# A fused graph layer: the copy of M1 first in a group, counts loaded later, T3 and T4 ahead of further gathers

**Trace summary.** One profiled execution on the slowest core, in us unless ns is written; L12 is line 12 of the kernel. 1 busy time (PEld: TensorE's weight loads), 2 busy tenths in 40 slices (PEclk: granted clock), 3 DMA queues, 4 the chain that ended last, 5 costly groups with the idle time before them and its releaser, 6 DMA issues.

```text
span 2987.9 us, 64726 instructions
## 1 busy us (share of the span) xinstructions
PE 2541.7 (85%) x15279; PEld 2312.5 (77%) x15280; DVE 1963.0 (66%) x3645; ACT 1792.6 (60%) x3333; POOL 1048.6 (35%) x1386
## 2 busy tenths in 40 slices
PE   4788888888988888888888888888888888888887
PEld 3777787777878787787877878778787787777876
DVE  5667777777777666666666666566666666666665
ACT  3455656665665655666656666566665666666655
POOL 5333434333343333333233333333333333333232
PEclk9899999999989999999999999999999999999999
DMA  5344434434343434333343333433434334333342
GB/s 148 114 128 134 143 132 143 138 127 154 116 147 117 142 120 140 115 131 128 125 140 119 127 137 116 140 126 121 146 109 137 126 126 140 112 134 128 125 140 86
DMA packets 200957, 386.87 MB, mean 129 GB/s; under 512 B 56232, under 2 KB 56232, under 8 KB 200896
## 3 DMA queue, kind: packets, MB, share of 16 engines
q1 hardware_dynamic: 125856, 207.98, 20.4%
q10 hardware_dynamic: 52096, 103.45, 9.2%
q0 software_dynamic: 22960, 74.96, 8.9%
HBM read 284.23 MB, written 102.83 MB: 130 GB/s over the span
## 4 chain that ended last, share of the span: by engine, by line
PE 61%; issue 10%; DVE 9%; ACT 9%; ACTq 9%; DVEq 1%; DMA 1%; SPq 0%; POOL 0%; POOLq 0%
PE ps_c L1004 27%; PE ps_g L1004 26%; PE ps_hT L1004 7%; ACTq L287 5%; ACT rows L634 5%; DVE raw L855 2%; ACT ps_hT L559 2%; DVE raw L852 2%; DVE rows L896 2%; ACT ps_c L590 2%; ACTq L642 1%; DVE side_more_lo L832 1%; DVEq L278 1%; ACTq L262 0%; DMA side_more_gath<-in_x,side_more_rec 0%
## 5 line engine op out<-in xcount | busy, mean ns | idle before, releaser
L1004 PE MATMUL ps_c<-op_hi,w_hi 128*128 128x256 f32 x2744 | 860.7, 314 | 390.7 <-ACT ps_c L590 356.6
L1004 PEld LDWEIGHTS ps_c<-op_hi,w_hi 128*128 128x128 f32 x2744 | 597.5, 218 | 429.9 <-ACT ps_c L590 371.7
L1004 PE MATMUL ps_c<-op_lo,w_hi 128*128 128x256 f32 x2744 | 843.8, 308 | 0.0
L1004 PE MATMUL ps_c<-op_hi,w_lo 128*128 128x256 f32 x2744 | 841.3, 307 | 0.0
L1004 PE MATMUL ps_g<-w_hi,hid_hi 128*128 128x512 f32 x1564 | 621.7, 398 | 1.5 <-DVE hid_lo L866 1.5
L1004 PE MATMUL ps_g<-w_hi,hid_lo 128*128 128x512 f32 x1564 | 615.4, 393 | 0.0
L1004 PE MATMUL ps_g<-w_lo,hid_hi 128*128 128x512 f32 x1564 | 614.2, 393 | 0.0
L1004 PEld LDWEIGHTS ps_c<-op_lo,w_hi 128*128 128x128 f32 x2744 | 600.6, 219 | 11.4
L1004 PEld LDWEIGHTS ps_c<-op_hi,w_lo 128*128 128x128 f32 x2744 | 600.7, 219 | 0.0
L896 DVE SCALAR_TENSOR_TENSOR rows<-ps_g,rows 128x512 f32 (+1 forms) x391 | 270.3, 691 | 315.1 <-PE ps_g L1004 203.5
L468 POOL TENSOR_TENSOR inv_std<-var_eps,minus_half 128x4 f32<-128x4 f32 x98 | 102.4, 1045 | 1009.6 <-DVE var_eps L915 1009.6
(11 more groups left out here) (103 smaller groups left out, 3776.2 us busy)
## 6 DMA issues: line engine op xcount, KB each, us to landing
xT_in<-in_xT SPq DMA_DIRECT2D x196, 512.0 KB, 4.7
rows<-in_x SPq DMA_DIRECT2D x97, 1024.0 KB, 5.3
out<-rows ACTq DMA_DIRECT2D x97, 1024.0 KB, 4.7
side_base_rec<-by_dst SPq DMA_DIRECT2D x196, 1.0 KB, 2.8
side_base_gath<-in_x,side_base_rec POOLq DMA_INDIRECT x196, 3.6
side_more_rec<-by_dst SPq DMA_DIRECT2D x91, 1.0 KB, 1.7
side_more_gath<-in_x,side_more_rec POOLq DMA_INDIRECT x91, 3.9
rows<-in_W SPq DMA_DIRECT2D x1, 1024.0 KB, 6.1
```

Of the source, the lines that this page charges most:

```text
L1004: return nc.tensor.matmul(out_, a, b, start=start, stop=stop, skip_group_check=True)
```

**Old kernel.**

- median of 3 runs: 2990.79 us (2983.06 to 2993.63)
- the profiled execution: 2989.64 us, span 2987.9 us
- busy: PE, PEld: 2541.7 us (85%), 2312.5 us (77%)
- busy: DVE, ACT, POOL: 1963.0 us (66%), 1792.6 us (60%), 1048.6 us (35%)
- mean granted TensorE clock: 0.917
- chain that ended last: PE 61%, issue 10%, DVE 9%, ACT 9%, ACTq 9%

**Reference program.**

```python
def layer(x, edge_index, W1, b1, W2, b2):
    src, dst = (edge_index[0], edge_index[1])
    agg = jax.ops.segment_sum(x[src], dst, num_segments=N_NODES)
    h = x + agg
    h = jax.nn.relu(h @ W1 + b1)
    h = h @ W2 + b2
    return jax.nn.relu(h)
x = _layernorm(x + layer(x, edge_index, W1, b1, W2, b2), axis=-1)
```

**Change tried.** ScalarE: seed_y is the first work of a group. The seed of side 0 for the next group moves from the end of the group before to just behind it; T3 and T4 are split at two separate places, around the hidden block C11; the loads of the counts and the splits of gathered windows come later, side 1's base window behind C21. VectorE: it loads the counts after keeping M5 and places the windows of side 0 after the hidden block C11, those of side 1 after the layer-norm statistics. GpSimd: it loads the counts ahead of the norm factors, gathers the two base windows, forms T3 and T4, gathers the further windows, and then takes the low parts of T3 and T4. TensorE and SyncE are as before.

```diff
             def round_(g, factors=True):
+                gather_rest(g, further_windows(pool, g))
+                n = further_windows(pool, g + 1)
                 if factors:
                     norm_factors(g - 2, FULL)
-                gather_rest(g)
-                gather_first(g + 1)
+                gather_base(g + 1)
                 last_sums(g)
+                gather_more(g + 1, n)
+                last_remainders(g)
...
-            def drain_third(g):
-                act.wait_ge(t3_ready, g + 1)
-                nc.scalar.copy(op_hi[:, T3], r11).then_inc(op_hi_ready, 1)
-                act.wait_ge(t4_ready, g + 1)
-                nc.scalar.copy(op_hi[:, T4], r21).then_inc(op_hi_ready, 1)
+            def drain_third(g, ready, b, r):
+                act.wait_ge(ready, g + 1)
+                nc.scalar.copy(op_hi[:, b], r).then_inc(op_hi_ready, 1)
...
             def body(g, shape, then, after, first_group=False):
-                if then:
-                    n = further_windows(act, g + 1)
                 seed_y(g)
+                if then:
+                    seed_hT(0, g + 1)
+                drain_third(g, t3_ready, T3, r11)
+                hidden(g, C11)
+                seed_z(g)
+                drain_third(g, t4_ready, T4, r21)
+                if then:
+                    split_hi(sides[0].base, g + 1)
                 if not first_group:
                     seed_g2(g, 0)
                 if then:
-                    first_windows(0, g + 1, n)
-                drain_third(g)
-                hidden(g, C11)
-                seed_z(g)
-                if then:
-                    first_windows(1, g + 1, n)
+                    n = further_windows(act, g + 1)
+                    first_further_windows(0, g + 1, n)
                 hidden(g, C12)
                 hidden(g, C22)
                 hidden(g, C21)
                 if not first_group:
                     seed_g2(g, 1)
                 if then:
+                    split_hi(sides[1].base, g + 1)
+                    first_further_windows(1, g + 1, n)
                     rest_further(act, 0, g + 1, n, split_hi)
                     drain_first(g + 1)
                     seed_hT(1, g + 1)
                 seed_g2(g, 2)
+                if then:
+                    rest_further(act, 1, g + 1, n, split_hi)
                 if not first_group:
                     normalise(g - 1, FULL, (0, 1))
                 if shape[1] == TILES:
                     seed_g2(g, 3)
                 if then:
-                    rest_further(act, 1, g + 1, n, split_hi)
                     drain_second(g + 1)
-                if after:
-                    seed_hT(0, g + 2)
...
             def body(g, shape, then, after, first_group=False):
-                if then:
-                    n = further_windows(dve, g + 1)
                 if not first_group:
                     residual(g - 1, FULL, 2)
                     statistics(g - 1, FULL, 2)
+                keep_m5(g)
+                if then:
+                    n = further_windows(dve, g + 1)
+                hidden(g, C11)
                 if then:
                     first_windows(0, g + 1, n)
-                keep_m5(g)
-                hidden(g, C11)
-                if then:
-                    first_windows(1, g + 1, n)
                 sum_c12(g)
                 sum_c22(g)
...
                     for t in range(TILES):
                         mean_and_variance(g - 1, FULL, t)
                 if then:
+                    first_windows(1, g + 1, n)
                     rest_further(dve, 0, g + 1, n, place(0, g + 1))
                     drain_first(g + 1)
```

More of the change, by code:

```diff
@@ L474, in norm_factors, with gather_base, gather_more, gather_rest @@
                 nc.gpsimd.tensor_scalar(shift[0:r, 0:n], t, -1.0, 0.0, ALU.mult, ALU.add).then_inc(norm_ready, 1)
[L476 to L482, removed]
+            def gather_base(g):
                 for s in range(UNITS):
-                    if not early:
-                        gather(sides[s].base, g)
+                    gather(sides[s].base, g)
+            def gather_more(g, n):
                 for s in range(UNITS):
                     first_further(pool, s, g, n, gather)
-            def gather_rest(g):
-                n = further_windows(pool, g)
+            def gather_rest(g, n):
                 for s in range(UNITS):
@@ L499, in last_sums, with last_remainders @@
                 nc.gpsimd.tensor_tensor(r21, t2, r21, ALU.subtract).then_inc(t4_ready, 1)
+            def last_remainders(g):
                 wait_alone(pool, op_hi_ready, 7 * g + HI_T3)
@@ L507, in round_ @@
             def round_(g, factors=True):
+                gather_rest(g, further_windows(pool, g))
+                n = further_windows(pool, g + 1)
                 if factors:
                     norm_factors(g - 2, FULL)
-                gather_rest(g)
-                gather_first(g + 1)
+                gather_base(g + 1)
                 last_sums(g)
-            gather_first(0)
-            gather_rest(0)
+                gather_more(g + 1, n)
+                last_remainders(g)
+            gather_base(0)
+            pool.wait_ge(table_ready, 2)
+            n = further_windows(pool, 0)
+            gather_more(0, n)
+            gather_rest(0, n)
             pool.wait_ge(table_ready, 3)
-            gather_first(1)
+            n = further_windows(pool, 1)
+            gather_base(1)
             last_sums(0)
+            gather_more(1, n)
+            last_remainders(0)
             round_(1, factors=False)
@@ L521, in _ @@
                 round_(g)
+            gather_rest(groups - 1, further_windows(pool, groups - 1))
             norm_factors(groups - 3, FULL)
-            gather_rest(groups - 1)
             last_sums(groups - 1)
+            last_remainders(groups - 1)
             norm_factors(groups - 2, FULL)
@@ L643, in store, with first_further_windows @@
                               rows[0:r, bass.ds((g % RING) * TILES, n), :]).then_inc(stored, 16)
-            def first_windows(s, g, n):
-                split_hi(sides[s].base, g)
+            def first_further_windows(s, g, n):
                 first_further(act, s, g, n, split_hi)
             def body(g, shape, then, after, first_group=False):
+                seed_y(g)
                 if then:
-                    n = further_windows(act, g + 1)
-                seed_y(g)
+                    seed_hT(0, g + 1)
[5 more added lines that the diff above has]
+                    split_hi(sides[0].base, g + 1)
                 if not first_group:
@@ L691, in _ @@
             n = further_windows(act, 0)
-            first_windows(0, 0, n)
-            first_windows(1, 0, n)
+            for s in range(UNITS):
+                split_hi(sides[s].base, 0)
+                first_further_windows(s, 0, n)
             act.wait_ge(w2_loaded, 16)
@@ L700, in _ @@
             drain_second(0)
-            seed_hT(0, 1)
             act.wait_ge(table_ready, 3)
```

**Forecast.** TensorE was taken as the bound, waiting for ScalarE's copy of M1: 2990.8 less 320 us (4.6 us in about 70 groups) less 28 us (28 early groups) is 2643, given as 2650 us, range 2570 to 2780.

**Outcome.** The edit saved 15.1% of the run time.

The kernel takes 2537.59 us (median of 4 runs, 2536.88 to 2539.1) against 2992.21 us before (2983.06 to 2994.49); the ratio is 0.8486, with a 95% interval of 0.8468 to 0.8505. The prediction was 2650 us, in a range of 2570 to 2780: the direction was right, and the gain was larger than the range allowed.

A forecast was written before the change was run, and what follows sets the result against it.

The forecast's parts named there:

- The wait before M2: TensorE's 3.79 us wait per group for ScalarE's copy of M1: about 0.8 us stays, saving 3.0 us a group.
- The seed: ScalarE's seeding of ps_hT, ahead of the copy of M1: moving it behind the copy takes about 1.05 us away there.
- About 4.6 us in each steady group: In about 70 groups without further windows: 3.0 us of shorter wait plus about 1.7 us of clock, 320 us.
- The clock: TensorE's granted clock, 0.50 for about 3.4 us after the 3.79 us gap, stays 1.00 under 1 us: about 1.7 us back.
- The early groups: In about 28 early groups VectorE waits for a side 0 further window before summing C12: gain allowed 1 us each.
- the loads: ScalarE's register loads on L287, ahead of the copy of M1: moving them behind it takes about 1.9 us away there.
- T3 and T4 off the path: On GpSimd, T3 and T4 come about 2 us earlier, which is off the path.
- Side 1's slack: VectorE's side 1 split, now ahead of the first drain, takes about 1.2 of the 1.4 us its seed came early.

**Why the prediction had the right cause and too small a gain.**

**The main cause, as measured.** TensorE waited in turn for things that ScalarE and VectorE did too late, and the order was repaired link by link. With only ScalarE's copy of M1 put first (its seed of ps_hT and its loads behind it) the kernel went from 2992 to 2771 us. With the other ScalarE work moved behind its copy of bank Y into bank Z as well, it was 2651 us. With side 1's windows placed behind C22 and C21 and VectorE's loads moved too, and GpSimd as before, it was 2529 us; the full change is 2538 us. In the full change TensorE waited 31.1 us for the copy of M1 over the run, against 356.6 us before. In the other direction, the full change with seed and loads put back ahead of the copy took 3001 us: while the copy of M1 is late the rest of the change brings nothing, and moving the copy first is alone worth only half of the gain.

**The wait before M2: right.** The prediction took the 3.79 us wait for the copy of M1 as the loss and said that 0.8 us of it would stay. The full change shows 0.35 us there and 0.23 us before M5, and the kernel with GpSimd's old order 0.90 us in one piece. The seed was put at 1.05 us a group; put back alone it cost 98 us, 1.0 a group.

**About 4.6 us in each steady group: right in size, incomplete in its parts.** The prediction put 3.0 us on the shorter wait and about 1.7 us on the clock, 320 us for 70 groups. The 68 groups from the 29th on gave 333.1 us, 4.9 each: 3.2 us less idle time and 1.7 us less busy time. But the prediction treated the copy of M1 as the one limit. With that copy alone put first, a steady group took 25.7 us and not 23.7, because M3 then waited 1.74 us for ScalarE's copy of bank Y. That the full change also cleared this second wait was not in the sum; the sum came out since all later work was assumed to keep up.

**The clock: the gain was right, the contrast behind it was not one of length.** That the clock would stay at 1.00 behind gaps under 1 us came out: it is 1.00 over the last 68 groups of the full change. But the prediction also set a gap of 3.79 us with a fall beside one of 3.60 us without, which suggests a limit between the two. The length alone sets none: the trace of the kernel before has another gap of 3.60 us, to 676.13 us, with the granted clock at 0.50 behind it. PE at the gap that the prediction had and at this one, then the window behind this one (stretch, length, busy by engine, PEclk, DMA share, GB/s):

```profile
584.09 0.38 PE L1004 MATMUL ps_c<-op_hi,w_hi 128*128 128x256 f32 x1 [3.60 <-ACT ps_c L590]
...
676.13 0.58 PE L1004 MATMUL ps_c<-op_hi,w_hi 128*128 128x256 f32 x1 [3.60 <-ACT ps_c L590]
```

```profile
676.20:680.00 3.80, 3.80 (x18) 3.80 (x19) 2.53 (x4) 3.31 (x8) 1.65 (x2) 0.50 0.34 126
```

With ScalarE's loads alone put back, a wait of 2.47 us too had a granted clock of 0.50 (1.2 GHz) behind it, and the run's matmuls took 112 us longer. Behind waits of 1.39 us each group the mean clock stayed at 0.987. So the same length of gap can pass with and without a fall; what separates them is not settled here.

**The early groups: this is the step that failed.** The prediction allowed 28 early groups 1 us each, 28 us, since VectorE would wait for a further window of side 0, behind ScalarE's late loads, before it sums C12. They gave 117.0 us, 4.2 each; with that term right the sum is 2990.8 - 320 - 117 = 2554 us, 16 from the result. The savings of the steady groups were there in the early ones too: TensorE's wait for the copy of M1 fell from 94.2 to 5.0 us over the 28 groups, and its busy time by 33.6 us. The allowance took nearly all of this away again for a hold-up of the sums C12 and C22. That hold-up did not grow: TensorE waited 26.6 us for C22 in these groups before and 18.6 us after, 0.7 us a group. Timelines of ACT, DVE and PE in one such group after the change, where it waited 0.27 us:

```profile
505.15 0.62 ACT L630 COPY ps_g<-b_all 128x512 f32<-128x512 f32 x1
505.86 0.62 ACT L553 CAST side_more_hi<-side_more_gath 128x512 fp32r<-128x512 f32 x1
```

```profile
507.16 0.69 DVE L838 TENSOR_TENSOR side_more_lo<-side_more_gath,side_more_hi 128x512 fp32r<-128x512 f32 x1
507.76 0.88 DVE L887 SCALAR_TENSOR_TENSOR ps_c<-ps_c,b_step,raw 128x256 f32<-128x256 f32 x2
508.55 0.69 DVE L893 TENSOR_TENSOR ps_c<-ps_c,raw 128x512 f32<-128x512 f32 x1
```

```profile
509.29 0.38 PE L1009 MATMUL ps_c<-op_hi,w_hi 128*128 128x256 f32 x1 [0.27 <-DVE ps_c L893]
```

The loads stand between the two ScalarE rows in program order and leave 0.1 us idle there (505.77 to 505.86). Where they ran is seen in the chain of the same kernel, between copies that were already under way:

```profile
503.89 0.28 ACTq L287
504.17 0.18 ACT op_hi L585
...
504.52 0.28 ACTq L287
504.80 0.50 ACT side_base_hi L553
```

The prediction gave no price for the loads in this place; at the head of a group it had put them at about 1.9 us, and they cost that there: the idle time ahead of the copy of M1 is 3.03 us with them and 1.18 us without. There they came after the store, whose wait for the normalised tiles had left nothing queued on ScalarE. Here the sequencer did them while copies queued ahead were still running. The Trainium skill, page "Advanced Engine Details and Errata", section "Engine Queue Depths", gives ScalarE a queue of 8 instructions; the trace agrees in that the loads ran under copies issued before them, and no run here shows the depth. Also, the kernel before placed the windows of both sides ahead of C12, and the change took side 1 out of there. With all of ScalarE's work ahead of the copies of M1 and of bank Y moved as in the full change, but side 1 left ahead of C12 and VectorE's and GpSimd's loads as before, M4 waited 2.70 us for C22 in such a group, just behind 2.35 us of VectorE's work on side 1, and the group took 27.9 to 29.5 us instead of 26.2; the prediction counted what was added before C12 and not what was removed.

**T3 and T4 off the path: right, but for the first groups.** GpSimd's old order under the rest of the change took 2528.55 us, so its reordering bought nothing. In the full change the low part of T3 is taken behind the further gathers, and TensorE waited 9.0 us for it in the first groups, up to 5.21 us at once; with the old order this wait is not there and the first 28 groups are 12 us shorter.

**Side 1's slack: right for the steady groups.** VectorE's split for side 1 ahead of the first drain was to fit into 1.4 us of slack. In the 68 later groups of the full change TensorE waited once ahead of an aggregation, 1.3 us; in the early groups it waited 22 times, 9.9 us in all.

**What to carry to other kernels.**

When one engine's late copy stops TensorE, list every later deadline of that engine as well: moving the first copy early is worth only what the next late one leaves, here 221 of 455 us. Price register loads by what is queued ahead of them: ScalarE's two cost it about 1.9 us a group behind a wait that drains the engine, and 0.1 us behind queued copies. And when work is moved across a wait, count what leaves the place as carefully as what enters it.

**What the runs showed that was not expected.**

With ScalarE's loads alone put back ahead of the copy of M1, a wait of some 2.47 us in the steady groups cost more than its length: beside 194 us of added idle time there were 112 us of slower matmuls (busy time 2390.6 to 2502.5 us).

GpSimd's earlier sums slow VectorE down. In the full change T3 and T4 are formed (L492 and L493) while VectorE takes the remainders of T1 and T2 (L867), as POOL and DVE show in one group:

```profile
1315.27 1.30 POOL L492 TENSOR_TENSOR raw<-raw 128x512 f32<-128x512 f32 x1 [0.64 <-DVE raw L861]
1316.53 1.74 POOL L493 TENSOR_TENSOR raw<-raw 128x512 f32<-128x512 f32 x1
```

```profile
1315.60 3.21 DVE L867 TENSOR_TENSOR op_lo<-raw,op_hi 128x512 fp32r<-128x512 f32 x2
```

The costliest groups of the two kernels give that operation over the run, in the full change and then with GpSimd's old order:

```profile
L867 DVE TENSOR_TENSOR op_lo<-raw,op_hi 128x512 fp32r<-128x512 f32 x196 | 313.1, 1636 | 0.0
```

```profile
L861 DVE TENSOR_TENSOR op_lo<-raw,op_hi 128x512 fp32r<-128x512 f32 x196 | 137.7, 744 | 0.0
```

The mean goes from 744 to 1636 ns, and VectorE's busy time from 1865.7 to 2045.6 us. The Trainium skill, page "SBUF — State Buffer", section "Who interferes with whom", says that a VectorE instruction with two inputs in SBUF contends with a GpSimd instruction that reads SBUF; the trace agrees, as both are of that kind here and the remainder takes 1636 ns against 744. It costs the kernel little: TensorE waits 0.23 us before M5, and without it the wait for the copy of M1 is 0.90 instead of 0.35 us, with the steady group at 23.7 us either way.
